# Experts' blocks in the order of their tokens' tiles, with the result rows gathered during the blocks

**Trace summary.** The page is one execution under the profiler, slowest core; times in us unless marked ns, Lnnn a source line. Parts: engine busy times, 40 slices in busy tenths (PEclk is TensorE's granted clock), DMA queues, the critical chain, the costliest instruction groups (busy, mean ns, idle before and its releaser), DMA issues. The chain is left out here.

```text
span 3071.8 us, 49968 instructions
## 1 busy us (share of the span) xinstructions
PE 2293.7 (75%) x10879; PEld 1802.4 (59%) x10880; DVE 1512.9 (49%) x3026; ACT 1199.8 (39%) x2471; POOL 700.6 (23%) x719
## 2 busy tenths in 40 slices
PE   2777776888888868964195399977999234999990
PEld 1344443666666647854174288866888233888880
DVE  6788875888888873346033645342010540111113
ACT  1788843777777732231021132223222311222220
POOL 0000011777777710020502411000100023000006
PEclk9999997999999999985598699988999656999995
DMA  5311122777777710000286322202222022555544
GB/s 217 144 64 64 64 76 86 210 213 213 213 213 213 213 42 33 0 3 24 98 262 189 108 67 63 78 26 81 70 69 67 2 96 98 195 200 181 204 158 130
DMA packets 186915, 364.52 MB, mean 119 GB/s; under 512 B 55682, under 2 KB 139063, under 8 KB 182135
## 3 DMA queue, kind: packets, MB, share of 16 engines
q1 hardware_dynamic: 141352, 218.24, 22.0%
q0 software_dynamic: 45520, 145.80, 16.5%
HBM read 286.88 MB, written 77.05 MB: 118 GB/s over the span
## 5 line engine op out<-in xcount | busy, mean ns | idle before, releaser
L1981 PE MATMUL gnn_p<-gnn_y,gnn_counts_wide 128*128 (+1 forms) x2500 | 554.0, 381 | 2.6 <-DVE R_kept L1916 2.4
L1981 PEld LDWEIGHTS gnn_p<-gnn_y,gnn_counts_wide 128*128 128x128 f32 x2500 | 473.0, 191 | 69.5 <-DVE R_kept L1916 6.9
L851 POOL DMA_INDIRECT kv_pair<-kv,gather_idx x448 | 426.5, 952 | 151.2 <-issue 107.0
L1852 ACT CAST gnn_counts_wide<-gnn_counts 128x1664 f32<-128x1664 uint16 x100 | 157.8, 1579 | 422.8 <-PE gnn_p L1981 404.6
L951 PE MATMUL p_edge_q<-QX_kept,onehot_turned 128*128 x904 | 264.3, 416 | 62.5 <-ACT onehot_turned L914 59.9
L951 PEld LDWEIGHTS p_edge_q<-QX_kept,onehot_turned 128*128 128x128 f32 x904 | 155.5, 191 | 165.4 <-issue 149.7
L558 PE MATMUL adj_p<-adj_onehot_src,adj_onehot_key 128*128 128x416 f16 x1200 | 237.1, 348 | 10.0 <-DVE adj_onehot_src L532 7.5
L959 PE MATMUL p_sums<-R_kept 128*128 128x264 f32 x896 | 237.3, 388 | 0.0
L1698 POOL DMA_INDIRECT combine_y<-slots_out,CSLOT x100 | 97.4, 974 | 611.6 <-DVE CSLOT L1730 581.7
L1347 ACT ACTIVATE experts_hidden<-experts1p_hidden,pack 128x256 f32<-128x256 f32 x232 | 110.0, 474 | 303.8 <-PE experts1p_hidden L1376 303.8
L1376 PE MATMUL experts1p_hidden<-experts_turned,pack 128*128 128x256 f32 x928 | 206.9, 381 | 1.2 <-DVE experts_turned L1300 1.2
(11 more groups left out here) (323 smaller groups left out, 3328.0 us busy)
## 6 DMA issues: line engine op xcount, KB each, us to landing
pack<-experts SPq DMA_DIRECT2D x27, 2052.0 KB, 8.2
gnn_counts<-adj SPq DMA_DIRECT2D x400, 104.0 KB, 2.2
adj<-adj_counts SPq DMA_DIRECT2D x100, 208.0 KB, 1.9
experts_rows<-slots_in SPq DMA_DIRECT2D x60, 256.0 KB, 4.5
slots_out<-experts_y SPq DMA_DIRECT2D x58, 256.0 KB, 4.9
pack<-experts SPq DMA_DIRECT2D x27, 513.0 KB, 4.1
experts_rest<-experts SPq DMA_DIRECT2D x60, 130.0 KB, 4.6
kv_pair<-kv,gather_idx POOLq DMA_INDIRECT x448, 3.8
```

The lines of the kernel that those rows point to most:

```text
L851: pool.indirect_dma_start(kv[r][:, j, :], None, a["kv"], bass.IndirectOffsetOnAxis(ap=idx[r][:, j:j + 1], axis=0)).then_inc(kv_in[r], 16)
L1852: act.copy(wide[b][:], raw[r][:].rearrange("p q s -> p (q s)")).then_inc(wide_ready, 1)
L1981: mm = pe.matmul(bank[:, off:off + D], wide[b][:, j * P:(j + 1) * P], y[:, at(n), :].squeeze(1), start=first and off == 0, stop=last and ( ...
```

**Starting point.**

| | us |
|---|---|
| median of three runs | 3072.06 |
| the profiled execution | 3073.55 |
| its span | 3071.8 |
| scatter, blocks, combine of layer 0 | 71, 139, 74 |
| scatter, blocks, combine of layer 1 | 71, 423, 74 |

**Task.**

```python
logits = ln(x) @ Wr + br                     # 3125 rows, 8 experts
p, e = top_k(softmax(logits), 2)             # two experts for each row
w = p / p.sum(-1, keepdims=True)
y = gelu(xe @ W1[e] + b1[e]) @ W2[e] + b2[e]  # only for the two experts of a row
x = x + (t + sum_j w[:, j] * y[:, j])        # layer 0: t = ln(x); layer 1 has no t
```

**Patch.**

1. **Ranks tile by tile.** A pair's rank counts the rows of the lower tiles first and then those of the lower partitions of its own tile. The two matrix products now take the membership of all tiles (200 columns instead of 8), the running sum goes over the totals, and two instructions over 200 elements are added.
2. **The order of the blocks** (`Order`, new, about 40 DVE instructions and 4 matrix products behind the scatter's normalising). For each block it computes the tiles of its first and last row, sorts the blocks by the last tile, and puts slot and expert of the n-th block into one word of ORDER. SP reads that word (`block_of`) ahead of each rows' load and of each store. The weights of the first two blocks wait for the table.
3. **NEED.** The 25 tiles form seven groups of four (the last has one). NEED[g] says how many blocks in that order hold rows of group g or lower ones. A third table, WHEN, is computed and not read.
4. **One stage `experts` instead of blocks and combine.** POOL, which had nothing to do in the blocks, first adds X to the normalised rows in layer 0, and then for each group counts stored blocks in a loop from zero (waits on the two store semaphores), and issues the group's gathers. DVE does its sums behind the last block, without a barrier: three instructions a tile in layer 0, two in layer 1. The output of layer 1 is stored by SP behind the blocks.

With the reference's inputs the router gives layer 0 28 filled blocks and layer 1 29 (29 steps in both). By the rule above the groups need these many stored blocks:

| group | 0 | 1 | 2 | 3 | 4 | 5 | 6 |
|---|---|---|---|---|---|---|---|
| layer 0 | 9 | 12 | 16 | 21 | 28 | 28 | 28 |
| layer 1 | 10 | 11 | 20 | 27 | 27 | 29 | 29 |

The core of the diff:

```diff
+            dve.tensor_tensor(member[:].rearrange("p e t -> p t e"), hit1[:], hit2[:], ALU.add).then_inc(cnt_ready, 1)
+            dve.wait_ge(sums_ready, 1)
+            totals, prefix = pTot[:, 0:NEXP * NT], pPre[:, 0:NEXP * NT]
...
+            link(dve.tensor_tensor(before[:].rearrange("p e t -> p (e t)"), cum[:].rearrange("p e t -> p (e t)"), totals,
+                                   ALU.subtract))
+            link(dve.tensor_tensor(before[:].rearrange("p e t -> p (e t)"), before[:].rearrange("p e t -> p (e t)"), prefix,
+                                   ALU.add))
...
-            shape = [1, NBLK + 2, NEXP - 1]
-            link(dve.tensor_tensor(past[:], binc[0:1, 0:NEXP - 1].unsqueeze(1).to_broadcast(shape),
-                                   C[0:1, C_COUNT:C_COUNT + NBLK + 2].unsqueeze(2).to_broadcast(shape), ALU.is_le))
-            link(dve.tensor_reduce(expert[:], past[:], AX.X, ALU.add))
-            link(dve.tensor_copy(k["BLOCKEXP"][:], expert[:]))
...
+def block_of(nc, engine, k, j):
+    word, = table_values(nc, engine, k["ORDER"], j, [511])
+    why = "the chip computed the table within these bounds"
+    return (nc.s_assert_within(word & 63, 0, NB - 1, skip_runtime_bounds_check_because=why),
+            nc.s_assert_within(word >> 6, 0, NEXP - 1, skip_runtime_bounds_check_because=why))
...
 def moe_scatter
         def _(sp):
+            sp.wait_ge(order.ready, 1)
             for b in range(2):
-                e, = table_values(nc, mybir.EngineType.SP, k["BLOCKEXP"], b, [NEXP - 1])
+                _, e = block_of(nc, mybir.EngineType.SP, k, b)
...
+def experts(k, layer):
+        def _(sp):
+            def load_rows(j, b, used):
+                slot, e = block_of(nc, mybir.EngineType.SP, k, j)
+                wait_if(sp, turned, used)
+                sp.sem_inc(tally, 1)
+                sp.dma_start(rows[b][:], slots_in[at(slot)].squeeze(0)).then_inc(rows_in[b], 16)
+                return e
+            def store(j, b, ready):
+                slot, _ = block_of(nc, mybir.EngineType.SP, k, j)
+                sp.wait_ge(y_ready, ready)
...
         def _(pool):
-            pool.wait_ge(r_ready, 2)
-            for n in range(NT):
-                for j in range(TOPK):
-                    pool.indirect_dma_start(y[:, n, j, :], None, a["slots_out"], bass.IndirectOffsetOnAxis(
-                        ap=k["CSLOT"][:, n, j:j + 1], axis=0)).then_inc(y_in[n], 16)
+            if not layer:
+                pool.tensor_tensor(normed[:], normed[:], X[:, 0:NT, :], ALU.add).then_inc(residual, 1)
+            pool.wait_ge(slots_ready, 2)
+            for g in range(NGRP):
+                pairs = pool.value_load(k["NEED"][0:1, g:g + 1], min_val=1, max_val=NBLK // 2)
+                with pool.Fori(0, pairs) as i:
+                    pool.wait_ge(y_out[0], 16 * (i + 2))
+                    pool.wait_ge(y_out[1], 16 * (i + 1))
+                    pool.sem_inc(tally, 1)
+                for n in range(GN * g, min(GN * g + GN, NT)):
+                    for j in range(TOPK):
+                        pool.indirect_dma_start(back[:, n, j, :], None, a["slots_out"], bass.IndirectOffsetOnAxis(
+                            ap=k["CSLOT"][:, n, j:j + 1], axis=0)).then_inc(back_in[n], 16)
...
-            parts = (add_first, add_second) if layer else (add_first, add_second, add_row, shift_row, spread_of)
+            half = [0]
+            copy_turned(0, 0)
+            over_blocks(dve, step)
+            parts = (add_first, add_second) if layer else (add_first, add_second, spread_of)
```

More of the change, by code:

```diff
@@ L1224, in mlp_blocks @@
         block = s.enter_context(nc.Block())
[L1225 to L1233, removed]
         @block.sync
         def _(sp):
[L1237 to L1275, removed]
@@ L1296, in copy_turned @@
                 wait_if(dve, hidden_done, HC * (j - 1))
[L1297 to L1304, removed]
+                dve.tensor_copy(tT[b][:], pT[:]).then_inc(tT_ready, 1)
             def step(j, b, i, first, last):
@@ L1662, in _ @@
                                   ALU.add).then_inc(rows_ready, 1)
+            order.vector(dve)
+        @block.tensor
+        def _(pe):
+            order.tensor(pe)
         @block.gpsimd
@@ new lines, in sem @@
+        def sem(what):
+            return s.enter_context(nc.semaphore(tag + what))
+        pack = k["PACK"] = [sb(f"pack{b}", [P, SIZE]) for b in range(2)]
+        pack_in = k["PACK_IN"] = [sem(f"pack_in{b}") for b in range(2)]
+        keep_rows = s.enter_context(ExitStack())
+        if layer:
+            with ExitStack() as only:
+                moe_scatter(k, layer, only.enter_context(nc.sbuf_tensor(tag + "normed", [P, NT, D], F32)))
+        else:
+            normed = keep_rows.enter_context(nc.sbuf_tensor(tag + "normed", [P, NT, D], F32))
+            moe_scatter(k, layer, normed)
@@ new lines, in experts @@
+        rows = [sb(f"rows{b}", [P, BR, D]) for b in range(2)]
+        tT = [sb(f"turned{b}", [P, KD, BT]) for b in range(2)]
+        hid = [sb(f"hidden{b}", [P, HC, BT]) for b in range(2)]
+        y = [sb(f"y{b}", [P, BR, D]) for b in range(2)]
+        rest = [sb(f"rest{b}", [P, SIZE - G]) for b in range(2)]
+        back = sb("back", [P, NT, TOPK, D])
+        sums, warm = [sb(f"sum{b}", [P, D]) for b in range(RING)], sb("warm", [P, 1])
+        pT = s.enter_context(nc.psum_tensor(tag + "p_turned", [P, KD, BT], F32))
@@ new lines, in experts @@
+        pH = [s.enter_context(nc.psum_tensor(f"{tag}p_hidden{c}", [P, 4 * P], F32)) for c in range(NH)]
+        pY = [[s.enter_context(nc.psum_tensor(f"{tag}p_y{b}{r}", [P, 4 * P], F32)) for r in range(BR)]
+              for b in range(2)]
+        rows_in = [sem(f"rows_in{b}") for b in range(2)]
+        turned, tT_ready = sem("turned_done"), sem("tt_ready")
+        hidden_done, gelu_done, y_done = sem("hidden_done"), sem("gelu_done"), sem("y_done")
+        y_ready, y_out = sem("y_ready"), [sem(f"y_out{b}") for b in range(2)]
@@ new lines, in step @@
+            def step(j, b, i, first, last):
+                half[0] = i + b
+                copy_turned(j + 1, 1 - b)
+                dve.wait_ge(y_done, j + 1)
+                dve.wait_ge(rest_in[b], 16 * (i + 1))
+                wait_if(dve, y_out[b], 16 * i if not first else 0)
+                for r in range(BR):
+                    ins = dve.tensor_tensor(y[b][:, r, :], pY[b][r][:, 0:D], rest[b][:, B2 - G:], ALU.add)
+                ins.then_inc(y_ready, 1)
+            def add_first(n):
+                dve.wait_ge(back_in[n], 16 * TOPK * (layer + 1))
+                if not layer:
+                    dve.wait_ge(residual, 1)
+                dve.scalar_tensor_tensor(out=sums[n % RING][:], in0=back[:, n, 0, :], scalar=k["W12"][:, n, 0:1],
+                                         in1=X[:, n, :] if layer else normed[:, n, :], op0=ALU.mult,
+                                         op1=ALU.add).then_inc(first_done, 1)
@@ new lines, in _, with step @@
+        @block.scalar
+        def _(act):
+            def step(j, b, i, first, last):
+                if not first:
+                    act.wait_ge(y_done, j - 1)
+                for h in range(HC):
+                    act.wait_ge(hidden_done, HC * j + h + 1)
+                    act.activation(hid[b][:, h, :], pH[h % NH][:, 0:BT], ACT.Gelu,
+                                   bias=pack[b][:, B1 + h:B1 + h + 1]).then_inc(gelu_done, 1)
+            act.activation(warm[:], k["EPSC"][:], ACT.Gelu)
+            over_blocks(act, step)
```

410 lines of the change are left out of this document (262 added, 148 removed).

**Predicted.** Both combines were taken as paced by POOL's serial indirect DMAs while PE stands. Terms -39.6 + 10 + 2 + 0.5 - 45.5 + 0.5 = -72 take 3072 to 3000 us; forecast 2990 to 3012, full range 2983 to 3028.

**After the run.** The kernel now needs 2.2% less time.

The changed kernel took 3004.91 us (median of four runs, 3003.99 to 3009.61) against 3073.47 before in the same comparison: ratio 0.9779, 95% interval 0.9762 to 0.9796. The profiled execution took 3004.06 us with a span of 3002.3, 69.5 less than the one before.

What follows compares the result with a forecast made beforehand.

Steps and rivals of the forecast that it cites:

- Tail of layer 0: Layer 0, last block's sum to next stage: 18 gathers stay behind, two counting loops add 5.6 us; -39.6 us.
- What the gathers cost: Layer 0's blocks: 32 gathers beside them take DMA time from the blocks' transfers; +10 us, bounds 4.7 to 16.9.
- SP's reads: Layer 0's blocks: reading the order word ahead of the rows' load delays rows; +2 us, 0 to 5.5.
- Start of layer 0: First block of layer 0: its rows come behind an SP read of the order table; +0.5 us.
- what costs nothing: Order table hides under the scatter, POOL's 18 us sum hides before group 0, routing 0 +- 0.8 us.
- Tail of layer 1: Layer 1, last sum to end: ten gathers stay, POOL and DVE tie; 3026.0 instead of 3071.8, -45.5 us.
- Layer 1's blocks: Gathers beside layer 1's blocks cost nothing, 0 to +4 us; a weight load lands in 8.2 of 14.25 us.
- (a): Layer 0's blocks become bound by transfers and late rows: +16.9 + 5.5 instead of +12, 3010 to 3020; chance 0.15.
- (d): Counts hold every group back to the last store, both layers end later, about 3101 us; chance 0.03.
- (e): Gathers beside the blocks hold up layer 1's weights; gain lost at 22 us landings, about 3075; chance 0.04.
- (b): Counting loops in both tails are dear, 1 us a turn, +22 us a layer: 3044 us; chance 0.08.
- (c): Cheap: transfers fill idle slots (+4.7), SP's reads hide, a turn is 0.13 us: 2989 us; chance 0.10.

Runs made afterwards that it cites:

- e4: Changed kernel with each counting loop on POOL run twice in a row; 3050.2 us, 0.9917 of the kernel before.
- e2: Changed kernel with every count in layer 0 at least 28, so all its gathers follow the last store; 3039.5 us, ratio 0.9889.
- e3: Changed kernel with SP reading the block's ORDER word three times instead of once ahead of each rows' load; 3005.3 us, ratio 0.9773.
- e9: Changed kernel with two lines swapped: POOL waits for DVE's mask before adding the residual rows; 2996.5 us, ratio 0.9749.
- e5: Changed kernel with CSLOT formed at the scatter's end, plus blocks of the same last tile ordered by first tile; 2996.1 us, ratio 0.9744.
- e6: Changed kernel with CSLOT formed at the scatter's end, plus POOL summing three groups right behind their gathers; 3000.1 us, ratio 0.9754.
- e7: Edits of e5 and e6 together, POOL summing four groups in layer 0 and five in layer 1; 3002.3 us, ratio 0.9761.
- e8: As e7, but POOL's sums follow the next group's gathers, three groups in layer 0, four in layer 1; 2988.8 us, ratio 0.9721.

**Why the prediction was nearly right.**

The forecast was -72, the profiled executions differ by 69.5. By its steps:

- **Tail of layer 0, -39.6:** measured -42.6 (75.2 to 32.6). First gather 3.85 behind the last sum (forecast 2.7), 17 steps of 1.36 with the loops in them (1.304), 3.27 and 2.35 behind them. The wrong step is the loops' 5.6 in series: ahead of groups 5 and 6 POOL idles 0.36 and 0.38 us instead of 0.30, so they added 0.14, and the slower steps and ends took back part of the gain. A turn costs 6.6/14 = 0.47 us, at the top of the bounds, not 0.2; but POOL's sequencer counts beside the gathers that it has issued:

```profile
L1822 POOLq FUSED_REGOPS  x14: 50/50/50, 1688.4 to 1694.7; - x14
L1822 POOLq ALU_OP  x14: 32/32/36, 1688.7 to 1694.9; - x14
L1822 POOLq COMPARE_BRANCH  x14: 40/45/50, 1688.8 to 1695.0; - x14
```

  The loop ahead of group 5 runs from 1688.4 to 1695.0, the gathers of group 4 from 1684.70 to 1695.4. At 1688.4 the third of them had just begun (1687.75), and the code of all eight stands ahead of the loop, so five were issued and waiting. In the Trainium skill, Advanced Engine Details and Errata, section Engine Queue Depths, GpSimd's queue holds 8; the five waiting here fit that and do not test it. Price and place of the loops were both wrong, and e4 took them apart.
- **What the gathers cost, +10:** 10.3 by e2. The size is right. The wait was placed wrongly: the sum had weights alone, and it is as much the rows: between e2 and after PE waits 4.5 us longer for weights (8.4 to 12.9) and 4.1 longer for rows (3.4 to 7.5).
- **SP's reads, +2:** two more a block cost nothing (e3). Of B's 11.7 the 1.4 us without gathers may hold some of the term; no run shows it.
- **Start of layer 0, +0.5:** A rose by 9.8. This is the step that failed, in "what costs nothing": POOL's sum was weighed against the first group, which waits for it, and not against DVE beside it. In the Trainium skill, SBUF — State Buffer, section Who interferes with whom, POOL, when it reads that on-chip memory, shares a pair of ports with those DVE instructions that read two tensors from it or run in a two-port mode, which a `tensor_scalar` can; whichever starts first holds the pair for its whole length, and a DVE instruction with one such input outside these modes is not touched. The traces agree in all points that they show: 13.69 us behind POOL, 0.19 ahead of it, and the copies (0.69) and the block's sum with one input from that memory (0.76, e9 at 1531.98) untouched. The trace of before shows the like at the very POOL sums of the earlier trace rows from which the price of 18 us was taken: beside them a DVE sum of two such tensors takes 4.09 us, behind them 1.49.

```profile
1364.37 17.99 POOL L1429 TENSOR_TENSOR X_kept<-X_kept,ln_rows 128x1280 f32<-128x1280 f32 x5 [278.10 <-issue]
1367.35 4.09 DVE L1440 TENSOR_TENSOR X_kept<-X_kept,R_kept 128x1280 f32<-128x1280 f32 x1 [5.93 <-POOL X_kept L1429]
...
1383.74 1.49 DVE L1440 TENSOR_TENSOR X_kept<-X_kept,R_kept 128x1280 f32<-128x1280 f32 x1
```

- **Tail of layer 1, -45.5:** -45.1. The tie of POOL and DVE holds: DVE is busy from 2973.05 to 2996.25 with a gap of 0.1. Its sizes cancel by luck: the last gather starts 16.7 behind the last sum (19.5 forecast), but is summed 5.4 later (3.44), and the last store ends 6.0 after its issue (4.4).
- **Layer 1's blocks, 0:** first to last sum 399.07 us in both traces; the start of the stage, +0.5 in the forecast, came out 0.5 shorter. Routing and table: layer 0's first weights are issued at 1468.1, hidden under the scatter.
- **Not in the sum:** 2.7 us of the difference lie in stages that the change doesn't touch (1.0 ahead of layer 0's routing, 1.7 between the two mixtures). The start of layer 0's blocks alone varies from 1520.3 to 1525.3 between the runs above.

So 9.3 us at the start of layer 0 were missed, most of them the mask's; -3.0 in layer 0's tail, -1.0 at layer 1's start, -0.3 in B (11.7 for 10 + 2), +0.4 in layer 1's tail and -2.7 in untouched stages paid for most of it. One mechanism was absent from the working, and that the total still came within 2.6 us of the sum is in part luck. Rivals (a), (d) and (e) did not come: 32 gathers ran beside layer 0's blocks, B grew by 11.7 and not by 22, and layer 1's period stayed. Of (b) and (c), a turn costs 0.47 us, between the two, but hardly shows, and the gathers cost 10.3, not 4.7.

**What to carry to other kernels.**

Work given to an idle engine has to be weighed against what runs beside it: the price of POOL's sum was not its 13.65 us but a 0.19 us instruction on DVE that came 0.01 us too late, with the whole pipeline queued behind it, and moving one wait took it away. A loop that only counts is nearly free as long as its engine still has issued work to do (0.06 to 1.1 us of 6.2 to 6.6 here), and costs every turn once it hasn't. When two engines tie at the end of a stage, easing either one alone shows little; e5 and e6 each gained nothing in time, and together, with the sums in a place where POOL waited for no landing, 9 us.

**What the hardware showed that was not expected.**

- A gather of 128 rows beside the blocks cost 10.3/32 = 0.32 us of layer 0 and 1.25 to 1.36 behind them, though the DMA share there was already 0.84 without gathers (e2, 1585 to 1648).
- DVE's share of layer 1's tail could be cut from 25 tiles to 5 (e7) and D did not move. In e8 the last gather starts at 2979.13, just behind a 768 KB output store, and DVE stands until it lands:

```profile
2978.44 0.37 SPq L1819 DMA_DIRECT2D out<-X_kept  x1
2979.13 0.94 POOL L1837 DMA_INDIRECT experts_back<-slots_out,CSLOT  x1 [0.30 <-issue]
2984.15 0.48 DVE L1888 SCALAR_TENSOR_TENSOR experts_sum<-experts_back,W,X_kept 128x256 f32<-128x256 f32 x1 [5.79 <-DMA experts_back<-slots_out,CSLOT]
```

  That the stores are what delays it was not tried.
